# Order of the sums, the turns of the next x and one convolution behind the first pair of tiles

**Profile.** The page is one execution under the profiler, slowest core; times in us unless marked ns, Lnnn a source line. Parts: engine busy times, 40 slices in busy tenths (PEclk is TensorE's granted clock), DMA queues, the critical chain, the costliest instruction groups (busy, mean ns, idle before and its releaser), DMA issues.

```text
span 533.9 us, 6509 instructions
## 1 busy us (share of the span) xinstructions
PE 513.6 (96%) x2372; PEld 416.2 (78%) x2372; DVE 239.0 (45%) x302; ACT 145.1 (27%) x175; POOL 207.5 (39%) x124
## 2 busy tenths in 40 slices
PE   4799969999999999999999999999999999999996
PEld 3456858888888888888888888888888888888884
DVE  3879582328343363327334363327424453424311
ACT  2535432220323123131314123131313223031000
POOL 1577953251615333261605334261514424161200
PEclk9999988999999999999999999999999999999999
DMA  8994869530843338340843328341742313141212
GB/s 217 298 236 184 182 218 198 157 107 27 200 116 101 87 71 191 87 114 39 186 128 83 104 62 192 84 114 49 178 137 79 108 37 112 25 118 53 84 42 72
DMA packets 19575, 65.05 MB, mean 122 GB/s; under 512 B 3274, under 2 KB 3914, under 8 KB 18922
## 3 DMA queue, kind: packets, MB, share of 16 engines
q1 hardware_dynamic: 17690, 63.46, 45.3%
q10 hardware_dynamic: 1872, 1.41, 1.1%
HBM read 45.59 MB, written 18.87 MB: 121 GB/s over the span
## 4 chain that ended last, share of the span: by engine, by line
PE 87%; POOL 6%; DVE 3%; DMA 1%; issue 1%; ACT 1%; ACTq 0%; DVEq 0%
PE main L792 63%; PE conv L747 15%; PE rank L805 5%; PE main L797 3%; POOL w_lo L340 2%; DMA x_in<-in_x 1%; PE main L771 1%; DVE x_tr L535 1%; POOL x_lo L329 1%; POOL be_lo L365 1%; POOL as_st L321 1%; ACT x_hi L413 0%; POOL x_lo L313 0%; PE spare L760 0%; DVE y_stage L564 0%
## 5 line engine op out<-in xcount | busy, mean ns | idle before, releaser
L335 POOL TENSOR_TENSOR y_lo<-y_stage,y_hi 128x512 fp32r<-128x512 f32 x60 | 77.8, 1297 | 252.3 <-ACT y_hi L428 252.3
L792 PE MATMUL main<-w_hi,y_hi 128*128 128x512 f32 x512 | 161.0, 393 | 4.3 <-DVE res L663 4.3
L792 PE MATMUL main<-w_lo,y_hi 128*128 128x512 f32 x512 | 160.4, 392 | 0.0
L792 PE MATMUL main<-w_hi,y_lo 128*128 128x512 f32 x512 | 160.3, 392 | 0.0
L792 PEld LDWEIGHTS main<-w_hi,y_hi 128*128 128x128 f32 x512 | 96.7, 189 | 25.8 <-issue 4.7
L792 PEld LDWEIGHTS main<-w_lo,y_hi 128*128 128x128 f32 x512 | 96.7, 189 | 21.2
L792 PEld LDWEIGHTS main<-w_hi,y_lo 128*128 128x128 f32 x512 | 96.7, 189 | 20.8
L428 ACT ACTIVATE y_hi<-y_stage 128x512 fp32r<-128x512 f32 x64 | 40.5, 632 | 239.7 <-DVE y_stage L564 239.7
L554 DVE TENSOR_TENSOR y_add<-conv,ctx_all 128x512 f32<-128x512 f32 x64 | 44.3, 691 | 123.1 <-PE conv L747 122.6
L329 POOL TENSOR_TENSOR x_lo<-x_tr,x_hi 128x1032 fp32r<-128x1032 f32 x30 | 87.9, 2931 | 19.8 <-ACT x_hi L433 19.8
L564 DVE STREAM_TRANSPOSE y_stage<-y_add 128x512 f32<-128x512 f32 x64 | 75.5, 1180 | 6.9 <-POOL y_lo L335 0.5
(11 more groups left out here) (76 smaller groups left out, 283.2 us busy)
## 6 DMA issues: line engine op xcount, KB each, us to landing
res<-in_x SPq DMA_DIRECT2D x32, 512.0 KB
out<-res SPq DMA_DIRECT2D x31, 512.0 KB
x_in<-in_x SPq DMA_DIRECT2D x28, 512.0 KB, 11.5
w_raw<-in_L_ffn_kernel SPq DMA_DIRECT2D x16, 256.0 KB, 19.5
b_cur<-b_scratch SPq DMA_DIRECT2D x21, 128.0 KB, 2.5
la<-in_L_ffn_lora_A SPq DMA_DIRECT2D x4, 512.0 KB, 14.4
lb<-in_L_ffn_lora_B SPq DMA_DIRECT2D x1, 2048.0 KB, 14.2
b_scratch<-be_hi SPq DMA_DIRECT2D x4, 256.0 KB, 5.9
```

Source lines behind the costliest of these rows:

```text
L335: nc.gpsimd.tensor_tensor(y_part(y_lo, h, t, mh), y_stage[:, i % 2, :], y_part(y_hi, h, t, mh).bitcast(F32), ALU.subtract).then_inc(ylo_do ...
L792: mm(main[t][:, n * 512:(n + 1) * 512], lhs, rhs[:, k, n * 512:(n + 1) * 512], start=k == 0 and first, stop=False)
```

**Timings so far.**

| what | value |
|---|---|
| time, median of 3 runs | 536.11 us (535.37 to 537.95) |
| the profiled execution's own time | 535.7 us |
| its span in the profile | 533.9 us |
| PE matmul busy | 513.6 us, 96% of the span |
| DVE, ACT, POOL busy | 239.0 (45%), 145.1 (27%), 207.5 us (39%) |
| PE on the chain that ended last | 87% |
| PE main L792 <- DVE res L663 (all waits of this kind) | 4.3 us, once |
| granted PE clock by slice of 13.3 us, slices 5 to 8 | 9, 8, 8, 9 tenths |
| mean of one DVE sum (L663) | 1204 ns |
| mean of one DVE addition (L554), one y transpose (L564) | 691 ns, 1180 ns |

**Reference program.**

```python
# x: (64, 64, 1024), 8 groups of 8 samples
y = conv1d(x, conv_w, padding=4, groups=4) + (cond @ cond_w.T)[:, :, None] + cond_bias[None, :, None]
base = y @ kernel + bias                       # 1024 x 1024
A = einsum('bn,nri->bri', gate, lora_A)        # rank 32, one per group of 8 samples
B = einsum('bn,nor->bor', gate, lora_B)
delta = (y @ A.T) @ B.T + (y @ lora_A_shared.T) @ lora_B_shared.T   # by group
out = x + base + delta
```

**Change tried.** Three orders are altered; no operation is added or taken away.

- DVE: `finish(0, 0)` and `finish(0, 1)` stand in front of all eight turns of the x of group 1, which were made before and after `y_tile(0, 1, 3)`.
- PE: in unit (0, 1) the first convolution of unit (1, 0) stands behind all the dense products of the unit's first tile (`late`), not between its two halves.
- ACT: the copies of unit (0, 1)'s rank sums (`ax_high(1)`) stand between the two `x_high` of the next x, not behind both.

```diff
@@ ACT
-            def unit(b, h, y=True, low=True):
+            def unit(b, h, y=True, low=True, rank_first=True):
                 u = b * 2 + h
-                ax_high(u)
+                if rank_first:
+                    ax_high(u)
...
             act.wait_ge(xt_done, 2 * XC)
             x_high(2, 0, 0)
+            ax_high(1)
             x_high(2, 0, 1)
-            unit(0, 1)
+            unit(0, 1, rank_first=False)
@@ DVE
             ax_steps(0)
             y_tile(0, 1, 2)
-            x_turns(1, 0, 4)
             y_tile(0, 1, 3)
-            x_turns(1, 4, XC)
             finish(0, 0)
             finish(0, 1)
+            x_turns(1, 0, XC)
             unit(0, 1)
@@ PE
-            def unit(b, h, y=True, final=False):
+            def unit(b, h, y=True, final=False, late=False):
...
                 with_a(h)
-                if y:
+                if y and not late:
                     convolve(nb, nh, 0)
                 for k in range(4, KC):
                     dense(h, 0, k)
+                if y and late:
+                    convolve(nb, nh, 0)
                 pe.wait_ge(axlo_done, u + 1)
...
-            unit(0, 1)
+            unit(0, 1, late=True)
```

**Predicted.** TensorE was taken as the bound, except at one seam costing 4.34 + 2.69 = 7.03 us; 536.1 - 7.0 = 529.1 us. It predicted 529.0 us, 8 times in 10 between 527.4 and 531.8.

**Effect.** Change in run time: -1.1%.

The changed kernel took 531.19 us (median of 4 runs, 530.11 to 531.57) beside 536.75 us for the kernel before; the ratio is 0.9886, 95% interval 0.9867 to 0.9906. It is faster by 5.6 us; 7.0 were forecast. (The 536.11 us that the forecast started from was the median of the first three of these four runs of the kernel before.) The profiled execution of the changed kernel took 530.98 us, its span is 529.2 us, 4.7 less than the span of before.

What follows compares the result with a forecast made beforehand.

Steps and rivals of the forecast that it cites:

- 7.0 were forecast: Seam after the first pair's last product on TensorE: 4.34 us of wait plus 2.69 of slow matmuls, 7.03 us, all removed.
- both pieces: At TensorE's seam: the 4.34 us wait for the VectorE sum, and 2.69 us of slow matmuls behind it.
- the slow matmuls behind the wait: First 24 TensorE matmuls after the wait: 8.16 us against 5.47 later, costing 2.69; none expected slow after the change.
- 1 us to spare: Postponed convolution: first x_lo there at 85.1 us, TensorE comes to it at 86.3, about 1 us to spare.
- a wait of 4 us in its old one: Convolution in its old place: TensorE would come to it at 80.8 us and wait 4 us for x_lo.
- when VectorE is free: VectorE free at 69.94 us; fourth tile ends near 72.0, first sum near 73.1, before TensorE at 73.5: no wait.
- The term of the sum that was mis-sized: TensorE's wait for the first sum after the change: forecast as none, the sum ending 73.1 us, TensorE done 73.5.
- the old loss: Seam in the kernel before: 4.34 us wait plus 2.69 us slow matmuls, 7.03 us on the path setting the end.
- the new one: Same seam after the change: no wait for the first sum and no slow matmuls expected.

**Why the prediction came out, and where its sum was off.**

- **What made the kernel faster.** TensorE had stood still for 4.34 us behind the first pair of tiles, waiting for a sum on VectorE that stood behind eight turns of the next x, and had then run its next 24 matmuls in 8.16 us instead of 5.47. With the sums in front of the turns the wait is 1.37 us and the 24 matmuls take 5.68. These two pieces, 2.97 and 2.48 us, are the gain between the two first profiles; 0.73 of their 5.45 us went to a later arrival of TensorE at this place in the changed kernel's execution, which leaves the 4.7 us between the spans. Measured in the medians: 5.6 us, 536.75 to 531.19. The forecast named both pieces and the right sign, and 7.0 us; its 529.0 us was 2.2 us too low, inside its range. Of these, 0.6 are the kernel before, which the forecast took at 536.11.

- **The clock.** The forecast added the slow matmuls behind the wait to its price, from the row with 24 matmuls in 8.16 us and the clock at 8 tenths, and expected none after the change. Right: the granted clock in the stretch behind the wait was 0.51 before and 1.00 after. Of the gain between these two profiles nearly half is clock and not wait (2.48 of 5.45 us). That share varies: in a further profile of the kernel before the 24 matmuls took 7.05 us behind a longer wait, and there the clock's share is 1.4 us of some 6.2. The 0.21 us that the changed kernel still has over 5.47 are not clock: with a wait of only 0.28 us, and the clock at 1.00, the 24 matmuls took 5.70 as well.

- **The postponed convolution.** The forecast gave the first x_lo 1 us to spare in front of the convolution's new place, and a wait of 4 us in its old one. Measured: 2.1 us to spare in the changed kernel, where the x_lo came 1.4 us later than forecast and TensorE 2.3. With the sums in front, but the convolution (and the rank copies on ScalarE) in the old place, the program took 535.36 us (beside 537.37): TensorE waited 1.81 us for the sum, with slow matmuls behind, and 1.74 us for the x_lo. With the convolution alone in its old place, and the first sum found ready by TensorE because an operation in front of it on VectorE had been sped up, the program took 535.68 us (beside 536.79): TensorE waited 3.85 us for the x_lo, with 1.84 us of slow matmuls behind. Postponed alone, with the turns still in front of the sums, the convolution gave nothing: ratio 0.9995 (0.9981 to 1.0009). So nearly all of the gain needs both moves: either alone leaves TensorE with a wait at one place or the other, and with slow matmuls.

- **The move of the rank copies on ScalarE** is not part of the gain: without it the program took 530.17 us, ratio 0.9877, as with it (0.9879 to 0.9886 in three measurements).

- **The step that was off: when VectorE is free.** The forecast read from one row of before that VectorE comes to the turns at 69.94 us, and put the last y tile and the first sum there; so TensorE was to find the sum done, with no wait. That row hung on a 32 x 256 subtraction that took 0.73 us in that execution. In the changed kernel's profile it took 2.89 us, and the first sum started at 74.29 us instead of 71.9, while TensorE was done only 0.73 us later than counted: a wait of 1.37 us. The term of the sum that was mis-sized is this wait, 0 forecast and 1.37 us measured, with the 0.21 us behind it.

- **Why 2.89 us.** The subtraction's two operands lie in SBUF, and GpSimd works on y_lo, reading SBUF, at that time; the subtraction ends 0.27 to 0.29 us after GpSimd's second y_lo in every profile where it was long. With one operand in PSUM it took 0.41 us in the midst of GpSimd's work, and the program 528.86 us (beside 537.37); with both operands in SBUF but placed behind GpSimd's work it took 0.42 us, and the program 529.32 us (beside 536.79). Both take away the overlap, each in another way, and both bring the subtraction back to its usual time. That GpSimd holds it is shown by these durations; what the hold costs the program is less sharply known, 1.3 us on one chip (against the changed kernel with the rank copies in their old place) and 0.9 and 1.1 on two others, where the single times overlap. The Trainium skill, SBUF — State Buffer, section Who interferes with whom, states that a DVE instruction with two SBUF inputs contends with a GpSimd instruction that reads SBUF, and that this contention is an exclusive lock; the trace agrees that the two exclude each other, by these numbers. The same shows in the second unit, off the path, where the subtraction took 1.67 us until 0.29 us after an x_lo.

- **Why the gain is nevertheless not much smaller, and the luck in it.** The kernel before is held as well: in two further profiles of it the subtraction took 2.97 and 3.36 us, the wait for the sum was 6.15 and 6.6 us, and the times were 536.78 and 536.53. In nine profiles with this subtraction in its place and in SBUF it was held through the y_lo in seven. The profile that the forecast read showed one of the two that were not. Held against held, before lost 6.15 + 1.58 us at the seam (wait, and 7.05 against 5.47 for the matmuls) and the changed kernel 1.37 + 0.21: 6.2 us, beside 6.35 us between the medians on the same chip (536.70 and 530.35). So the forecast had the old loss too small, 7.03 us where 7.7 and 8.3 are found when it is held, and the new one too small, 0 instead of 1.6: the two errors have one origin and partly cancel, and that the time came so near is in that part luck.

- **What stays open.** What decides whether the subtraction comes in front of or behind the y_lo isn't settled. By the traces it was started 0.40 and 0.65 us ahead of the first y_lo where it was not held, and where it was, between 0.07 and 0.55 us ahead in six profiles and 0.23 us behind in the seventh; so the lead alone does not decide it. Nor is the spread of the kernel before explained by it: with the sum in PSUM that kernel had a median of 534.99 us beside 536.79, but still spread from 533.29 to 539.05.

**What to carry to other kernels.**

When a row of the profile fixes when an engine comes free, look whether an operation in front of it can be held by another engine, and compare that operation with its other instances (0.73 us where the others took 0.42 was the sign here): one profile shows one outcome of such a race. A move that takes an engine's wait away often needs a second move for the work that is now later; price both places before giving either up, since each alone was worth 0.3% or less here. And count the clock: a wait of 4.3 us cost 7.0.

**What the runs showed of the hardware.**

A VectorE subtraction that was ready ahead of GpSimd's next operation nevertheless waited through two GpSimd operations in a row: started at 66.45 us, with GpSimd's two y_lo from 67.00 for 2.53 us, it ended at 69.81. And the time lost to slow matmuls did not grow with the wait in front of them: 1.7 us behind a wait of 1.81, 1.84 behind 3.85 and 3.96, 2.69 behind 4.34, 1.58 behind 6.15 and 1.7 behind 6.6; behind waits of 0.28, 1.37 and 1.74 us the clock stayed at 1.00 and only 0.2 to 0.3 us were lost.
